# Written-out steps, quartered products and maxima on ScalarE's queue in a twelve-block transformer

## The chip, the cores and the metric

The kernel runs on one core of a Trainium2 chip. The time is the device time of one execution in microseconds (us); the span is what the profile covers of it. PE is TensorE, DVE is VectorE, ACT is ScalarE, POOL is GpSimd, and SP is SyncE, whose queue issued every transfer before the change.

## The reference

Twelve blocks follow each other; each adds its output to the stream and normalises. The change touches the two cross attentions (x0 and x3) and every layer norm.

```python
def _layernorm(x):                      # after each block, over 128 features
    return (x - mean(x)) / sqrt(var(x) + 1e-5)

def _L0_xattn_ref(srcQ, srcK, srcV, mask, Wq, bq, Wk, bk, Wv, bv, Wo, bo):   # 16 heads of 8
    Q = _split_heads(srcQ @ Wq + bq)
    K = _split_heads(srcK @ Wk + bk)
    V = _split_heads(srcV @ Wv + bv)
    scores = jnp.einsum('bhqd,bhkd->bhqk', Q, K)
    scores = jnp.where(mask == 0, jnp.float32(-10000.0), scores)
    attn = jax.nn.softmax(scores, axis=-1)
    out = jnp.einsum('bhqk,bhkd->bhqd', attn, V)
    ...
x = _layernorm(x + _L0_xattn_ref(x, ctx_1024, ctx_1024, mask_Bx1x1xS2_if1, ...))
...
x = _layernorm(x + _L3_xattn_ref(x, ctx_1024, ...))        # the same without mask, scaled
```

There are 8 batches of 100 queries and 1444 keys, all in float32.

## The kernel before, in words

**One stream, five programs.** The blocks a0, x0, f0, m1, x1, f1, a2, x2, f2, a3, x3, f3 run one after another on one core. Each engine has its program written by hand in order; semaphores bind them. The stream `X` is 128 features by 800 columns, handled in two halves of 400.

**A cross attention (x0, x3).** It runs one step per batch, 16 heads in each. Keys, and the score maxima, are split into three bf16 parts, so that bf16 matmuls give exact enough scores. A batch's *operands* `kk` and `qq` lie in one of two buffers; each has two halves of four head pairs (heads 0 to 7 and 8 to 15). Row 98 and up of `qq` hold the negated maxima, so that the second score matmul subtracts them.

In step b the engines do this, head by head:
- PE: `rows_of_queries`, L715, three matmuls (512, 512 and 420 keys) for the *next* batch, whose maxima DVE needs; `rows_of_keys`, L728, twelve matmuls that give the transposed scores of this batch, one head ahead; and after every fourth head `product`, L740, 48 matmuls in fp32 (96 in the trace, two passes each) of the exponentials with the values. In between stand three key pieces of batch b+2 (L686, heads 2 to 4), three value pieces (heads 10 to 12), and two small transposes of maxima (L703, heads 1 and 9).
- DVE: `maximum`, L925, one reduce per bank. It also evicts key pieces (L887 with the mask, L889), value pieces (L899, L901), splits the maxima (L910 to L917), makes the mask (L870, L876) and copies the product out (L994).
- ACT: three exponentials per head (L848), and the first bf16 part of the keys (L830).
- POOL: the other two parts (L805 to L809).
- SP: writes the key parts to memory (`keys_in`, L587), reads them back into the operands (`operand`, L596, L598, with the mask rows L603), the maxima (`maxima`, L610), the next context (L616) and mask (L625).

The scores have one set of banks: the next head's chunk waits for DVE's reduce of the same chunk. The transposed scores wait for ACT's exponential of the head before. Half 0 of an operand is reloaded when the second product of its batch is done, half 1 when the fourth is.

Steps 0 to 5 are a hardware loop of three turns with two steps each (`steps`); 6 and 7 are written out.

**A layer norm.** `norm_pe` (L199, L203), `norm_act` (L209, L212, L216) and `norm_dve` (L225, L230): a matmul with 1/128 gives the mean in all rows, DVE subtracts it, ACT squares, a second matmul gives the variance, ACT takes Ln and Exp (each with its table load), DVE multiplies. There are fourteen of them.

Of the kernel before, what the change touches and what calls it, by code (L numbers as in the profile page):

```python
# [74 lines left out]
def build(nc, x_in, ctx_in, mask0_in, mask2_in, packed_in, expert0_in, expert3_in, stages_in, out):  # L75
    with ExitStack() as scope:
# [12 lines left out]
        for kind, called, totals in (  # L89
# [8 lines left out]
                k=BEFORE + 6 * PIECES_OF_STEP + 6, kf=BEFORE + 6 * PIECES_OF_STEP + 6, split=3 * NB, split_act=3 * NB, kw=16 * NB, o=1 + NB, bc=8,  # L98
# [77 lines left out]

        def half(a, h):
            return a[:, h * HALF:(h + 1) * HALF]
# [15 lines left out]
        def norm_pe(pe, c):  # L194
            for h in range(2):
                pe.wait_ge(sem("ln_row"), 2 * c + h + 1)
                if c == 0 and h == 0:
                    pe.wait_ge(sem("consts"), 2)
                pe.matmul(PS[:, 6 + h, 0:HALF], mean_w[:, :], half(R, h), start=True, stop=True) \  # L199
                    .then_inc(sem("ln_mean"), 1)  # L200
            for h in range(2):
                pe.wait_ge(sem("ln_square"), 2 * c + h + 1)
                pe.matmul(PS[:, 6 + h, 0:HALF], mean_w[:, :], half(SQ, h), start=True, stop=True) \  # L203
                    .then_inc(sem("ln_var"), 1)

        def norm_act(act, c):
            for h in range(2):
                act.wait_ge(sem("ln_centred"), 2 * c + h + 1)
                act.activation(half(SQ, h), half(R, h), ACT.Square).then_inc(sem("ln_square"), 1)  # L209
            for h in range(2):  # L210
                act.wait_ge(sem("ln_var"), 2 * c + h + 1)
                act.activation(half(SQ, h), PS[:, 6 + h, 0:HALF], ACT.Ln, bias=epsc[:, :]).then_inc(sem("ln_log"), 1)  # L212
# [5 lines left out]
        def norm_dve(dve, c, rows, dst=None, affine=None):  # L218
# [34 lines left out]
        class Step:  # L253
# [30 lines left out]


# [295 lines left out]
        q_parts = nc.dram_tensor("q_parts", (3, 128, NB * 2 * S), BF16, kind="Internal").ap()  # L581
        def cross_sync(sp, L, c, masked):
            def keys_in(b, ahead):

                k = b.buf(ahead)
                sync_wait(sp, *at(L, "split", b.n(3, 3 * ahead + 3)))
# [31 lines left out]
            def mask(b, ahead):  # L618
                if masked:

                    if ahead == 3:
                        sync_wait(sp, *at(L, "kf", b.n(PIECES_OF_STEP, BEFORE + PIECES_OF_STEP)))
# [19 lines left out]
            for ahead in range(2):  # L642
# [2084 lines left out]
```

## Time and profile before

| | us |
|---|---|
| median of 3 runs (lowest, highest) | 3185.04 (3181.64, 3185.57) |
| the profiled execution | 3190.35 |
| its span | 3188.6 |
| PE busy | 2442.6 (77%) |
| DVE busy | 1964.0 (62%) |
| ACT busy | 1193.6 (37%) |
| POOL busy | 841.2 (26%) |

The mean granted clock of PE is 0.834 of full speed. Busy shares are means over stages with different limits, so each stage has to be read by itself. x0 lies between about 140 and 650 us, x3 between about 2585 and 3070.

### The profile page before, as it was taken

The page shows a single profiled execution, that of the slowest core. Times are in us where ns is not written, and L with a number is a line of the kernel's source. Part 1 is how long each engine was busy: PE and PEld are TensorE (multiplying, and loading weights), DVE is VectorE, ACT ScalarE, POOL GpSimd, SP SyncE. Part 2 cuts the span into 40 slices and gives each one's busy share as a digit, 9 for nine tenths or more (in the row PEclk, how much of TensorE's full clock was granted, in tenths as well). Part 3 has the DMA queues.
Part 4 walks back from the last instruction along what each step waited for, and adds up shares of the span by engine and source line. Part 5 has one row for each costly group of instructions (what it writes and reads, how often), then busy time and mean ns, then how long its engine had stood idle before and what let it go on. Part 6 is the DMA issues. An engine that isn't in the chain of part 4 may idle for free. (4 is left out here: it accounts for less than half of the span.)

```text
span 3188.6 us, 48725 instructions
## 1 busy us (share of the span) xinstructions
PE 2442.6 (77%) x18012; PEld 1565.8 (49%) x18012; DVE 1964.0 (62%) x3446; ACT 1193.6 (37%) x2004; POOL 841.2 (26%) x581
## 2 busy tenths in 40 slices
PE   6568878875669666798998999999853347898978
PEld 5326556632238454455554555556432224565743
DVE  6656667437842362576766766766448846666728
ACT  2214334633222233453445445533221112443555
POOL 2001001001410122175457435545511000010003
PEclk7658879975579877899999999998976656898979
DMA  1173545130001000000000000000000035545210
GB/s 69 47 121 81 103 83 97 18 124 0 0 19 60 9 0 26 17 16 23 7 17 7 16 23 7 7 14 7 1 37 0 0 68 85 99 81 89 48 69 37
DMA packets 53138, 130.06 MB, mean 41 GB/s; under 512 B 23684, under 2 KB 23684, under 8 KB 51644
## 3 DMA queue, kind: packets, MB, share of 16 engines
q1 hardware_dynamic: 52924, 127.16, 17.9%
q8 instruction: 140, 2.29, 0.3%
q14 instruction: 74, 0.61, 0.1%
HBM read 105.45 MB, written 20.69 MB: 40 GB/s over the span
## 5 line engine op out<-in xcount | busy, mean ns | idle before, releaser
L2462 POOL TENSOR_TENSOR arena<-arena,weights 120x800 f32<-120x800 f32 (+2 forms) x202 | 396.1, 2000 | 350.9 <-ACT weights L2090 350.9
L848 ACT ACTIVATE weights<-ps 120x400 f32<-120x400 f32 (+1 forms) x768 | 328.9, 509 | 390.5 <-PE ps L728 390.2
L1908 PE MATMUL ps<-arena 128*120 128x400 f32 (+2 forms) x832 | 322.6, 511 | 44.3 <-DVE arena L2276 34.5
L715 PE MATMUL ps<-arena 98*100 98x512 bf16 (+3 forms) x768 | 283.6, 438 | 68.9 <-issue 22.0
L1920 PE MATMUL ps<-arena 120*128 120x400 f32 (+2 forms) x832 | 315.9, 504 | 8.7 <-ACT arena L2100 8.7
L2276 DVE SCALAR_TENSOR_TENSOR arena<-ps,arena 120x800 f32<-120x800 f32 (+2 forms) x208 | 217.2, 1046 | 139.6 <-issue 113.8
L925 DVE TENSOR_REDUCE squares<-ps 100x1 f32<-100x512 f32 (+1 forms) x384 | 225.1, 650 | 121.5 <-PE ps L715 112.6
L728 PE MATMUL ps<-arena 101*120 101x100 bf16 (+1 forms) x3072 | 246.7, 232 | 55.7 <-ACT weights L848 29.6
L728 PEld LDWEIGHTS ps<-arena 101*120 101x120 bf16 (+1 forms) x3072 | 233.1, 147 | 96.2 <-ACT weights L848 42.9
L925 DVE TENSOR_REDUCE residual<-ps 100x1 f32<-100x512 f32 (+1 forms) x384 | 223.7, 649 | 54.8 <-PE ps L715 52.5
L805 POOL TENSOR_TENSOR arena<-arena 128x1444 f32<-128x1444 f32 x14 | 40.9, 2925 | 814.8 <-ACT arena L830 814.8
L1908 PEld LDWEIGHTS ps<-arena 128*120 128x120 f32 (+2 forms) x832 | 149.1, 184 | 184.3 <-issue 92.2
L2247 DVE TENSOR_REDUCE arena<-arena 120x16 f32<-120x1024 f32 (+2 forms) x104 | 126.0, 1217 | 176.5 <-ACT arena L2077 176.5
L1920 PEld LDWEIGHTS ps<-arena 120*128 120x128 f32 (+2 forms) x832 | 159.2, 192 | 136.3 <-issue 31.4
L2289 DVE TENSOR_TENSOR weights<-weights,arena 120x800 f32<-120x800 f32 (+2 forms) x176 | 211.7, 1203 | 1.7
L715 PEld LDWEIGHTS ps<-arena 98*100 98x100 bf16 (+1 forms) x768 | 97.6, 135 | 212.1 <-DVE residual L925 86.6
L1888 PE MATMUL ps<-weights,arena 128*120 128x512 f32 (+2 forms) x416 | 194.3, 603 | 4.6 <-DVE weights L2258 3.3
L740 PE MATMUL ps<-weights,arena 121*9 121x100 f32 (+1 forms) x6144 | 170.2, 272 | 12.7 <-issue 11.2
L2100 ACT ACTIVATE arena<-arena 120x800 f32<-120x800 f32 (+2 forms) x208 | 169.6, 859 | 24.6 <-POOL arena L2462 24.6
L740 PEld LDWEIGHTS ps<-weights,arena 121*9 121x9 f32 (+1 forms) x6144 | 150.2, 99 | 37.7 <-issue 29.5
L2077 ACT ACTIVATE arena<-ps 120x1024 f32<-120x1024 f32 (+2 forms) x104 | 106.4, 1023 | 106.7 <-PE ps L1888 106.6
L1341 PE MATMUL ps<-arena,weights 40*128 40x400 f32 x128 | 90.8, 889 | 56.1 <-DVE arena L1487 55.4
(364 smaller groups left out, 3879.8 us busy)
## 6 DMA issues: line engine op xcount, KB each, us to landing
arena<-k_parts SPq DMA_DIRECT2D x192, 180.5 KB
arena<-ctx_in SPq DMA_DIRECT2D x24, 722.0 KB, 6.8
k_parts<-arena SPq DMA_DIRECT2D x16, 1083.0 KB, 4.3
arena<-stages_in SPq DMA_DIRECT2D x18, 512.0 KB, 4.0
arena<-mask_in SPq DMA_DIRECT2D x8, 722.0 KB, 10.2
weights<-ctx_in SPq DMA_DIRECT2D x8, 722.0 KB
weights<-packed_in SPq DMA_DIRECT2D x1, 4826.0 KB, 21.5
arena<-q_parts SPq DMA_DIRECT2D x192, 25.0 KB
```

The costliest lines, as they stand in the source:

```text
L715: pe.matmul(PSF[0:S, CHUNK * first + c0:CHUNK * first + c0 + m], CB["qq"][k][0:phase1, h // 2, (h % 2) * S:(h % 2 + 1) * S], CB["kk"][k][0 ...
L728: mm = pe.matmul(PS[0:m, 3 + g, (t % 4) * S:(t % 4 + 1) * S], CB["kk"][k][0:ROWS, h // 2, t0:t0 + m], CB["qq"][k][0:ROWS, h // 2, (h % 2) ...
L740: mm = pe.matmul(PS[SLOT * q:SLOT * q + VW, 7, g * S:(g + 1) * S], CB["v"][b.buf()][0:m, t, h, :], CB[f"pt_{L}"][0:m, h % RING, t, :], sta ...
L848: act.activation(pt[0:rows, 4 * g:4 * g + 4, :].rearrange("p t s -> p (t s)"), PS[0:rows, 3 + g, 0:4 * S], ACT.Exp).then_inc(of(L, "exp"), ...
L925: dve.tensor_reduce(parts[:, h, j:j + 1], PSF[0:S, CHUNK * first + c0:CHUNK * first + c0 + m], AX, ALU.max) \
L1888: mm = pe.matmul(PS[0:XROWS[t], k + a, :], yt[b % 2][:, XCOL[t]:XCOL[t] + XROWS[t]], B2["wk"][t == LAT][:, 512 * a:512 * a + 512], start=T ...
L1908: mm = pe.matmul(PS[0:XROWS[t], k + a, c:c + UB2], yt[b % 2][:, XCOL[t]:XCOL[t] + XROWS[t]], B2["u"][:, int(t == LAT), a * UB2:(a + 1) * U ...
L1920: mm = pe.matmul(PS[:, a + 2 * (t == LAT), 0:UB2], y[b % 3][0:XROWS[t], t, :], s[0:XROWS[t], pos, a * UB2:(a + 1) * UB2], start=(pos == 0 ...
L2100: act.activation(s[0:m, pos, :], s[0:m, pos, :], ACT.Exp).then_inc(sem("x2_p"), 1)
L2276: dve.scalar_tensor_tensor(s[0:m, pos, :].rearrange("p (h s) -> p h s", h=UH), PSF[0:m, c:c + UW].rearrange("p (h s) -> p h s", h=UH), B2[ ...
L2289: dve.tensor_tensor(rm[0:m], s[0:m, first, :] if j == 0 else rm[0:m], s[0:m, pos, :], ALU.max).then_inc(sem("x2_max"), 1)
L2462: pool.tensor_tensor(a, a, B2["big"][0:XROWS[t]], ALU.subtract).then_inc(sem("x2_sub"), 1)
```

## The change

- *Loop:* the eight steps of x0 and x3 are written out (`written_out`) on PE, ACT, DVE, POOL and SP.
- *Product:* a block of 48 matmuls becomes four parts of 12, one behind each head from head 3 on; the last three parts go into the first heads of the next step, where DVE copies the product out at head 2.
- *Release of operands:* half 0 is reloaded when the transposed scores of heads 0 to 7 are done, half 1 when those of the whole step are.
- *Maxima:* ACT copies them from PSUM (behind its first exponential of heads 2 and 10), POOL splits them, and ACT issues the three transfers into the operand (heads 4 and 13). Before, DVE split them and SP issued them.
- *Keys:* ACT evicts key pieces. In x0 the multiplication with the mask is one POOL instruction over all 1444 columns, and the first part is one ACT instruction ahead of head 7. In x3 ACT also evicts the values.
- *Mask (x0):* for batches 2 and up it is made on POOL.
- *Before the loop:* the first maxima are issued ahead of half 1 of the second operand.
- *Norm:* one matmul with identity minus 1/128 gives the centred rows in PSUM; ACT squares from there and DVE multiplies from there. The Ln table is loaded at the norm's start; six other tables are loaded early.

```diff
@@ norm
-                pe.matmul(PS[:, 6 + h, 0:HALF], mean_w[:, :], half(R, h), start=True, stop=True) \
-                    .then_inc(sem("ln_mean"), 1)
+                pe.matmul(PS[:, 6 + h, 0:HALF], centring, half(R, h), start=True, stop=True) \
+                    .then_inc(sem("ln_centred"), 1)
...
+            act.preload_act_table(ACT.Ln)
             for h in range(2):
                 act.wait_ge(sem("ln_centred"), 2 * c + h + 1)
-                act.activation(half(SQ, h), half(R, h), ACT.Square).then_inc(sem("ln_square"), 1)
+                act.activation(half(SQ, h), PS[:, 6 + h, 0:HALF], ACT.Square).then_inc(sem("ln_square"), 1)
...
-                dve.wait_ge(sem("ln_mean"), 2 * c + h + 1)
-                dve.tensor_tensor(half(R, h), half(R, h), PS[:, 6 + h, 0:HALF], ALU.subtract) \
-                    .then_inc(sem("ln_centred"), 1)
@@ cross_sync
+            keys_in(zero, 1)
+            sp.wait_ge(*at(L, "scores", 1))
+            operand(zero, 1, 0)
             sp.wait_ge(*at(L, "k", 9))
             context(zero, 2)
             mask(zero, 2)
             maxima(zero, 0, 0)
+            sp.wait_ge(*at(L, "scores", 25))
+            operand(zero, 1, 1)
 
             def body(b):
-                n = 0 if b.i is not None else b.k
-                maxima(b, 0, 1)
-                if n + 2 < NB:
+                if b.k and b.k + 1 < NB:
+                    sync_wait(sp, *at(L, "t", b.n(3 * H)))
+                    operand(Step(b.k - 1), 2, 1)
+                if b.k + 2 < NB:
                     keys_in(b, 2)
-                if n + 1 < NB:
-                    maxima(b, 1, 0)
-                if n + 2 < NB:
-                    sync_wait(sp, *at(L, "pv", b.n(4, 2 + 2)))
+                    sync_wait(sp, *at(L, "t", b.n(3 * H, 3 * (H // 2))))
                     operand(b, 2, 0)
-                if n + 3 < NB:
+                if b.k + 3 < NB:
                     sync_wait(sp, *at(L, "k", b.n(PIECES_OF_STEP, BEFORE + PIECES_OF_STEP)))
                     context(b, 3)
                     mask(b, 3)
@@ cross_pe, body
-                    if h % 4 == 3:
-                        product(b, h // 4)
+                    if h >= 3:
+                        product(b, (h - 3) // 4, (h - 3) % 4)
+                    elif b.k:
+                        product(Step(b.k - 1), 3, h + 1)
@@ cross_pool
+            def mask(b, ahead):
+                k = b.buf(ahead)
+                pool.wait_ge(*at(L, "mask", b.n(16, 16 * ahead + 16)))
+                pool.tensor_scalar(CB["m01"], CB["mask"].bitcast(I32), 0.0, 0.0, ALU.is_equal, ALU.is_equal).then_inc(of(L, "m01"), 1)
+                pool.wait_ge(*at(L, "op1", b.n(208, 208 * (ahead - 1))))
+                pool.wait_ge(*at(L, "m01", b.n(1, ahead + 1)))
+                pool.tensor_scalar(CB["mrow"][k][0:2], CB["m01"][0:2], 0.0, wcol("maskab", 0)[0:2], ALU.is_equal, ALU.mult) \
+                    .then_inc(of(L, "mrow"), 1)
...
             def body(b, following, more):
+                split_maxima(b, 0, b.piece(0), 1)
                 if more:
                     split(b, 2)
+                if following:
+                    split_maxima(b, 1, b.piece(4), 0)
+                if masked and b.k + 3 < NB:
+                    mask(b, 3)
@@ cross_act
+            def key_piece(b, n, j):
+                c0, m = KEY_CHUNKS[j]
+                if j == 0:
+                    act.wait_ge(*at(L, "split", splits(b.k + 2, masked)))
+                act.wait_ge(*at(L, "k", n + 1))
+                act.activation(CB["kf"][:, c0:c0 + m], PS[:, 6, 0:m], ACT.Identity, bias=wcol(f"{L}_b", 1) if masked else 0.0) \
+                    .then_inc(of(L, "kf"), 1)
+            def masked_first_part(b):
+                act.wait_ge(*at(L, "split", splits(b.k + 2, masked) + 1))
+                act.wait_ge(*at(L, "kw", b.n(16, 32)))
+                act.activation(CB["kp"][:, 0, :], CB["kf"], ACT.Copy).then_inc(of(L, "split_act"), 3)
+            def maxima_out(b, ahead, n, j):
+                act.wait_ge(*at(L, "k", n + 1))
+                act.wait_ge(*at(L, "mxs", b.n(2, 2 * ahead + j)))
+                act.activation(CB["neg"][0:8], PS[0:8, 6, 0:S], ACT.Copy).then_inc(of(L, "kf"), 1)
+            def maxima_in(b, ahead, half_):
+                act.wait_ge(*at(L, "mxs", b.n(2, 2 * ahead + half_ + 1)))
+                k = b.buf(ahead)
+                for part in range(3):
+                    act.dma_start(CB["qq"][k][MAX_ROW + part:MAX_ROW + part + 1, 4 * half_:4 * half_ + 4, :]
+                                  .rearrange("c a (e n) -> c (a e) n", e=2), CB["mc"][half_][0:8, part, :]) \
+                        .then_inc(of(L, f"mx{half_}"), 16)
...
+                        if h == 2:
+                            maxima_out(b, 0, b.piece(0), 1)
+                        if h == 4:
+                            maxima_in(b, 0, 1)
+                        if following and h == 13:
+                            maxima_in(b, 1, 0)
+                        if more and 3 <= h <= 5:
+                            key_piece(b, b.piece(h - 2), h - 3)
+                            if not masked:
+                                first_part(b, 2, b.piece(h - 2), h - 3)
```

On PE, in a step of x0 before, behind head 11 (a row is line, operation, output from inputs and the shape; `L715` are the next batch's scores, `L728` the transposed ones, `L740` the product):

```order
L728 MATMUL ps<-arena 121x100 x4
L725 REGISTER_ALU
L728 MATMUL ps<-arena 120x100 x4
L725 REGISTER_ALU
L728 MATMUL ps<-arena 120x100 x4
L740 MATMUL ps<-weights,arena 9x100 x48
L714 REGISTER_ALU
L715 MATMUL ps<-arena 100x512
L714 REGISTER_ALU
L715 MATMUL ps<-arena 100x512
```

And now, heads 5 and 6 (`L718`, `L731` and `L744` are the same three in the changed kernel):

```order
L731 MATMUL ps<-arena 121x100 x4
L731 MATMUL ps<-arena 120x100 x8
L744 MATMUL ps<-weights,arena 9x100 x12
L718 MATMUL ps<-arena 100x512 x2
L718 MATMUL ps<-arena 100x420
L731 MATMUL ps<-arena 121x100 x4
L731 MATMUL ps<-arena 120x100 x8
L744 MATMUL ps<-weights,arena 9x100 x12
```

The 48 matmuls of a product are four groups of 12 now, one behind every head, and the register work of the loop is gone.

On POOL, the loop of x0 before, one step of two:

```order
L804 REGISTER_ALU
L805 TENSOR_TENSOR arena<-arena 128x1444
L167 REGISTER_ALU
L807 CAST arena<-arena 128x1444
L808 REGISTER_ALU
L809 TENSOR_TENSOR arena<-arena 128x1444
```

And now, from the end of step 0 to the end of step 1's key parts (`L842` to `L848` split maxima, `L816` and `L819` make the mask, `L827` multiplies the keys with it):

```order
L816 TENSOR_SCALAR arena<-arena 128x1444
L819 TENSOR_SCALAR squares<-arena,weights 2x1444
L842 CAST arena<-arena 8x100
L844 TENSOR_TENSOR arena<-arena 8x100
L846 CAST arena<-arena 8x100
L848 TENSOR_TENSOR arena<-arena 8x100
L827 TENSOR_TENSOR arena<-arena 128x1444
L830 TENSOR_TENSOR arena<-arena 128x1444
L832 CAST arena<-arena 128x1444
L834 TENSOR_TENSOR arena<-arena 128x1444
```

The mask of batch 3 now stands between the key parts of one step and the first split of maxima of the next.

On ACT, heads 3 to 5 of a step of x0 now (`L927` are the exponentials, `L883` the key pieces, `L907` the transfers of the maxima):

```order
L883 ACTIVATE arena<-ps,weights 128x512
L927 ACTIVATE weights<-ps 120x400 x2
L927 ACTIVATE weights<-ps 121x400
L907 DMA arena<-arena 1x8x100 x3
L883 ACTIVATE arena<-ps,weights 128x512
L927 ACTIVATE weights<-ps 120x400 x2
L927 ACTIVATE weights<-ps 121x400
L883 ACTIVATE arena<-ps,weights 128x420
```

The three transfers stand between an exponential and a key piece; before, ACT had neither here, only the first parts (`L830`).

## Rows read from the trace of the kernel before

**Rows 1.** Stretches, one per batch step of x0 (steps 2, 6, 7; sum of all eight):
```profile
core 0: us, PE busy (x) PEld busy (x) DVE busy (x) ACT busy (x) POOL busy (x), PEclk, DMA share, GB/s
...
338.80:396.80 58.00, 46.86 (x659) 34.58 (x660) 36.37 (x69) 22.23 (x51) 7.25 (x3) 0.81 0.44 81
...
557.80:599.50 41.70, 38.86 (x659) 29.75 (x657) 32.11 (x62) 21.01 (x49) 0.00 (x0) 0.96 0.23 34
599.50:627.70 28.20, 26.09 (x556) 21.52 (x553) 1.53 (x5) 19.29 (x46) 0.00 (x0) 0.94 0.01 3
sum 399.40, PE 342.64 PEld 254.73 DVE 251.37 ACT 174.94 POOL 43.47; mean PE 42.83 PEld 31.84 DVE 31.42 ACT 21.87 POOL 5.43
```

**Rows 2.** Stretches, step 5 of x3, and the sum of its eight steps:
```profile
2934.10:2979.40 45.30, 40.68 (x660) 29.36 (x659) 34.17 (x67) 22.08 (x51) 7.25 (x3) 1.00 0.50 83
...
sum 377.50, PE 332.59 PEld 245.48 DVE 239.68 ACT 174.89 POOL 43.48; mean PE 41.57 PEld 30.69 DVE 29.96 ACT 21.86 POOL 5.43
```

**Rows 3.** Timeline of PE behind the loop's back edge in x0, and a stretch:
```profile
345.58 1.36 PE L715 MATMUL ps<-arena 98*100 98x512 bf16 x3 [7.48 <-issue]
...
346.00:350.00 4.00, 4.00 (x27) 3.10 (x26) 3.19 (x6) 1.60 (x4) 0.00 (x0) 0.50 0.76 95
```

**Rows 4.** Timeline in step 6 of x0: start, length, engine, line [idle before]:
```profile
575.68 2.28 PE L740 MATMUL ps<-weights,arena 121*9 121x100 f32 x96
577.89 0.82 PE L715 MATMUL ps<-arena 98*100 98x512 bf16 x3
578.54 0.81 PE L728 MATMUL ps<-arena 101*121 101x100 bf16 x12
579.20 0.91 PE L715 MATMUL ps<-arena 98*100 98x512 bf16 x2
...
570.68 5.68 DVE L925 TENSOR_REDUCE squares<-ps 100x1 f32<-100x420 f32 x10
```

**Rows 5.** Groups by line in x0: busy us, mean ns | idle before:
```profile
L925 DVE TENSOR_REDUCE squares<-ps 100x1 f32<-100x512 f32 (+1 forms) x192 | 112.5, 649 | 61.7 <-PE ps L715 60.7 <-DVE arena L917 0.7
...
L805 POOL TENSOR_TENSOR arena<-arena 128x1444 f32<-128x1444 f32 x6 | 17.6, 2926 | 306.1 <-ACT arena L830 306.1
...
L830 ACT ACTIVATE arena<-arena 128x512 bf16<-128x512 f32 (+1 forms) x18 | 10.9, 604 | 74.5 <-DVE arena L887 74.5
L807 POOL CAST arena<-arena 128x1444 bf16<-128x1444 f32 x6 | 8.3, 1386 | 1.0 <-POOL arena L805 1.0
...
L870 DVE TENSOR_SCALAR arena<-arena 128x1444 f32<-128x1444 int32 x6 | 5.5, 914 | 1.7 <-DMA arena<-mask_in 1.0 <-DVE arena L917 0.7
...
L912 DVE TENSOR_TENSOR arena<-ps,arena 8x100 f32<-8x100 f32 x16 | 4.0, 250 | 0.5
```

**Rows 6.** Timeline of SP in step 2 of x0:
```profile
375.79 0.41 SPq L587 DMA_DIRECT2D k_parts<-arena  x1
380.35 2.04 SPq L610 DMA_DIRECT2D arena<-arena  x3
382.58 0.32 SPq L596 DMA_DIRECT2D arena<-k_parts  x1
...
390.19 0.35 SPq L625 DMA_DIRECT2D arena<-mask_in  x1
```

**Rows 7.** Transfers: busy tenths of 557 to 570 us, and the masks:
```profile
DMA  0026773009686989989889998799987965200000
...
arena<-mask_in SPq DMA_DIRECT2D x8, 722.0 KB, 10.2
```

**Rows 8.** Timeline, PE's first transposed scores in x0 and in x3:
```profile
228.31 0.92 PE L728 MATMUL ps<-arena 101*121 101x100 bf16 x7 [14.16 <-DMA arena<-arena]
...
2670.97 0.82 PE L728 MATMUL ps<-arena 101*121 101x100 bf16 x6 [11.73 <-DMA arena<-arena]
```

**Rows 9.** Timeline of the norm behind a2:
```profile
1212.84 0.57 DVE L225 TENSOR_TENSOR residual<-residual,ps 128x400 f32<-128x400 f32 x1 [0.37 <-PE ps L199]
...
1213.09 1.88 PE L203 MATMUL ps<-squares,mean_w 128*128 128x400 f32 x4 [0.30 <-ACT squares L209]
...
1213.99 1.28 ACT L212 ACT_TABLE_LOAD   x1
```

More of the change, by code:

```diff
@@ L282, in steps, with written_out @@
             body(RUN[1], False, False)
+        def written_out(body):
+            for k in range(NB):
+                body(Step(k), k + 1 < NB, k + 2 < NB)
         def self_buffers():
@@ L641, in cross_sync @@
             mask(zero, 1)
-            for ahead in range(2):
-                keys_in(zero, ahead)
-                for half_ in range(2):
-                    if ahead:
-                        sp.wait_ge(*at(L, "scores", 24 * half_ + 1))
-                    operand(zero, ahead, half_)
+            keys_in(zero, 0)
+            for half_ in range(2):
+                operand(zero, 0, half_)
+            keys_in(zero, 1)
+            sp.wait_ge(*at(L, "scores", 1))
+            operand(zero, 1, 0)
             sp.wait_ge(*at(L, "k", 9))
@@ L666, in body @@
                     mask(b, 3)
-                if n + 2 < NB:
-                    sync_wait(sp, *at(L, "pv", b.n(4, 2 + 4)))
-                    operand(b, 2, 1)
-            with sp.Fori(0, 2) as i:
-                for k in range(2):
-                    body(Step(k, i))
-            for k in range(4, NB):
+            for k in range(NB):
                 body(Step(k))
@@ L781, in body @@
                             values(b, 1, n(h - 5), h - 10)
-                    if h % 4 == 3:
-                        product(b, h // 4)
-            steps(pe, body)
+                    if h >= 3:
+                        product(b, (h - 3) // 4, (h - 3) % 4)
+                    elif b.k:
+                        product(Step(b.k - 1), 3, h + 1)
+                if not following:
+                    for part in range(1, 4):
+                        product(b, 3, part)
+            written_out(body)
             pe.wait_ge(*at(L, "o", 1 + NB))
@@ L804, in split @@
+            def split(b, ahead):
+                n = splits(b.k + ahead, masked)
+                if masked and ahead == 2:
+                    pool.wait_ge(*at(L, "kf", b.piece(3) + 1))
+                    pool.tensor_tensor(CB["kf"], CB["kf"], CB["m01"], ALU.mult).then_inc(of(L, "split"), 1)
+                    n += 1
                 pool.wait_ge(*at(L, "split_act", b.n(3, 3 * ahead + 3)))
                 pool.tensor_tensor(CB["kf"], CB["kf"], CB["kp"][:, 0, :], ALU.subtract).then_inc(of(L, "split"), 1)
-                pool_wait(pool, *at(L, "split", n(1)))
+                pool_wait(pool, *at(L, "split", n + 1))
@@ L840, in body @@
                 for h in range(H):
-                    if more and 3 <= h <= 5:
-                        first_part(b, 2, b.piece(h - 2), h - 3)
+                    if more and masked and h == 7:
+                        masked_first_part(b)
                     pt = CB[f"pt_{L}"][:, h % RING]
@@ L1413, in m1_act @@
             norm_act(act, C_M2)
+            act.preload_act_table(ACT.Gelu)
             for h in range(2):
@@ L1622, in f1_act @@
         def f1_act(act):
+            act.preload_act_table(ACT.Sigmoid)
             for h in range(2):
@@ L2554, in _ @@
             pool.memset(epsc[:, :], LN_EPS).then_inc(sem("consts"), 1)
+            loaded(pool, "ident")
+            pool.wait_ge(sem("consts"), 2)
+            pool.tensor_tensor(centring, ident, mean_w[:, :], ALU.subtract).then_inc(sem("consts"), 1)
             for L, c in LAYERS:
```

103 lines of the change are left out of this document (66 added, 37 removed).

## The prediction, before the changed kernel ran

> **What bounds the kernel now.** I read the slices first, to find the stages, then the table of stretches with one stretch per batch step of the two cross attentions x0 and x3, then the timeline inside a step, then the groups by line. Both cross stages run eight batch steps. The table [rows 1, 2] gives x0 399.4 us and x3 377.5 us, a quarter of the span, and the reader should see that no engine is full: over x0 PE is busy 342.6 us (much of it at a mean clock near 0.8), DVE 251.4, ACT 174.9, POOL 43.5. A step that loads new keys takes 58.0 us in x0 at a granted clock of 0.81 and 45.3 us in x3 at 1.00; step 6 of x0, which loads none, takes 41.7 us; step 7, with no scores to reduce, 28.2 us.
>
> Three things make a step longer than its work. (a) The loop's back edge: PE stands 7.48 us behind it with "issue" as the releaser, and in the stretch after it works at a granted clock of 0.50, the lower of its two levels (1.2 GHz) [rows 3]. It comes twice in x0 and twice in x3. (b) The product of four heads is one block: 96 matmuls in 2.21 us at full clock (start to start, 575.68 to 577.89) [rows 4], in which DVE runs dry. Without it PE needs 0.65 us for a head's three score matmuls and 0.65 us for its twelve transposed ones [rows 4], while DVE needs 0.57 us per reduce, 1.70 us per head (ten in 5.68 us) [rows 4]. (c) DVE does other work in between, the key pieces, the mask at 0.91, the splitting of the maxima at about 0.25 per instruction [rows 5], and PE's next scores wait for the reduce behind it.
>
> **The change, part by part. Pace of PE.** A product becomes four parts of 0.55 us (2.21 / 4), one per head, so a head is 0.65 + 0.65 + 0.55 = 1.85 us of PE against 1.70 of DVE: PE is now the limit, by a little. I take 1.95 with the handoffs. The six pieces of keys and values are fp32 matmuls of about 512 columns each; with 0.22 us for such a bf16 matmul (0.65 / 3) and four times that I put them at 1 us each, 6.1 in all and 3.3 for the values. A step with both is 16 x 1.95 + 6.1 = 37.3 us and step 6 is 34.5 us. DVE's own busy time, 36.4 us a step [rows 1], falls to about 31 (the key pieces, the splitting and in x0 the mask leave it) and no longer matters.
>
> **The loop.** All steps are written out, so (a) goes. In the written-out steps 6 and 7 of before no such gap stands. What is late next is the work itself.
>
> **ACT.** It had 22.2 us a step [rows 1]. It takes the key pieces (three, at about 0.57), the maxima from PSUM, in x3 the value pieces too, and six transfers of maxima. An issue of three took SP 2.04 us (380.35) [rows 6]; on ACT I take 1.9. It stands behind the first exponential of heads 4 and 13, and the other two exponentials of that head, and so PE's transposed scores of the next, queue behind it. Bounds: nothing, if the issue runs beside the engine; 3.8 us a step, if all of it shows. I take 2.5 to 3. One first part over 1444 columns costs about 1.4 us (three of 0.60 less two fixed parts) [rows 5] and in x0 stands ahead of head 7.
>
> **The chain of the next keys.** In x0 the mask is now a multiply on POOL, 2.93 us like the subtract [rows 5]. From the last key piece: 2.93 (multiply), 1.5 (first part), 2.93 + 1.39 + 2.93 + gaps = 7.4 (POOL), 4.7 until the keys are in memory (375.79 to 380.35 and the split's handoff) [rows 6], 10.3 until half an operand has landed (in a stretch of 13 us that holds one such half, the DMA engines are busy from about 1 to 11 us) [rows 7]. That is 26.9 us in x0, 23.9 in x3, and no maxima stand between on SP, which saves the 2 us there. The last key piece falls at 12.8 us into a step at PE's pace (5 heads, two key matmul groups and ACT's extras), about 14 with the transfer at head 4. So x0 could turn in 41 us and x3 in 38 to 39. In x3 that lies beside PE's 37.3 + 2.5 to 3 of ACT; I take 41 us there, mostly PE.
>
> **The wait that takes over in x0.** The mask of batch b+3 is issued behind half an operand and the context. The mask is issued 7.6 us after the first transfer of the half operand (382.58 to 390.19) [rows 6] and lands 10.2 us later [rows 7], so 7.5 us after the operand that starts the next step; since shorter steps keep the queue fuller I take 9. POOL then does mask work of two instructions over 1444 columns and only then the split of the maxima that ACT's transfer at head 4 waits for; behind that transfer on ACT stand key pieces 2 and 3. POOL's mask is not in the trace: its nearest row is the cast of the same length, 1.39 us [rows 5], the lower end DVE's 0.91, the upper the two-input form's 2.93. I take 1.4 each, and 2.4 for four small instructions (between 1.0, DVE's price, and 5.5, the cast's). Cycle: 9 + 2.9 + 2.4 + 1.9 (issue) + 3.5 (key pieces 2 and 3) + 26.9 = 46.6 us per step with keys. With both bounds of POOL 44 to 53.
>
> **Queue order.** Before the loop the first maxima were issued behind both halves of the second operand, the context and mask; PE waited 14.16 us for them in x0 and 11.73 in x3 [rows 8]. They now stand ahead of the second half, one half being ten us of the queue: 9 us less in each stage.
>
> The Trainium skill, "DMA: Bandwidth & Descriptors", section "Issuing engines are not separate DMA queues", says that transfers started by ScalarE, sync or GpSimd share the same 16 DMA engines, and that a second issuer only saves issue time. By it the move of the maxima to ACT is worth SP's 2 us and may be paid back on ACT. The trace does not contradict it: the transfer that PE waited 14 us for [rows 8] was late through the bytes ahead of it. The sum above counts no bandwidth gain either.
>
> **Sum of the steps.** x0: step 0 46.5 (still at half clock at first), five at 46.6, step 6 34.5 + 3.5 for ACT and a slow start = 38, step 7 25 (product parts fit under ACT's 19.3 us of exponentials, [rows 1] has 28.2): 342.5 against 399.4, saves 57. x3: 44 + 5 x 41 + 36.5 + 25 = 310.5 against 377.5, saves 67. Queue order 9 + 9.
>
> **Norms.** The mean and the subtraction become one matmul, and the Ln table is loaded before the first square. DVE's 0.57 goes from the path, and the 1.28 load that stood between square and Ln [rows 9] too; but the second variance matmul, 0.94 us (1.88 for two) [rows 9], then shows, which leaves 0.60 + 0.77, near 1.4 us each. Fourteen norms: 19.6 us. Bounds: 0.6 (the load hidden anyway) and 1.85 (both in full) a norm. The other preloads stand mostly where ACT waits for PE anyway; 2 us in all, bounds 0 and six loads, 7.7.
>
> Total: 57 + 67 + 18 + 19.6 + 2 = 164 us. The profiled execution took 3190.35 us, the median of the runs is 5.3 lower: 3185 - 164, and rounding, gives 3022 us.
>
> **The rivals.** *The mask does not bind.* If the mask lands earlier or POOL is quick, x0 turns in 41 us: 6 x 5.6 = 33 us less, 2990 us. For it: POOL is nearly idle. Against: a mask's 10.2 us is measured, and it is issued later in the step than now.
>
> *ACT is the link.* With the transfers ACT holds up to 30 us of work per step, in bursts at heads 3 to 5 and 10 to 13; each burst stops PE, whose clock then falls as it does after every stop [rows 3]. Four us more in each of the 14 steps that have them: 56, so 3078 us. For it: after the loop's gap PE ran at 0.50. Against: between bursts ACT has a third of its time free.
>
> *Slower than before.* A transfer issue on ACT can block while the queues are full, and the exponentials stand behind it. There are 28 groups of three. It takes 164 / 28 = 5.9 us on top of the 1.9 each to lose all; at 8 on top the time is 3245 us. SP's groups of three took 2.04 us even within a step, hence a small chance.
>
> *The change does nothing in the stages*, since DMA is the limit: an x0 step moves its bytes in 58.0 x 0.44 = 25.5 busy us [rows 1], well below 41, so only the norms would be left: 3164 us. I give it little.
>
> **Numbers.** Forecast 0.48 (its own range 3002 to 3050), mask does not bind 0.20, ACT is the link 0.22, nothing in the stages 0.05, slower 0.05. Faster by over 0.2% (6 us, what a measurement here can tell from no change) is 0.94, within it 0.01, slower 0.05. The range 2975 to 3085 reaches across both neighbours.
>
> **What would show it.** In the profile after: no "issue" gap between steps; PE with 24 product matmuls per head; x0 steps near 46 and x3 steps near 41 us; in x0 POOL's small casts starting after the mask's two instructions, and ACT idle at head 4 until they end; POOL's wait naming the mask transfer; PE waiting for k_parts or mask rows at an x0 step's start; the norm's Ln right behind the matmul. I am wrong if x3's steps are above 45 us, if the x0 steps are as short as x3's, or if the norms give under 1 us each.

## The result and the profile after

| | before | after |
|---|---|---|
| median of the runs (lowest, highest), us | 3185.14 (3181.64, 3185.57) | 3096.68 (3093.91, 3108.30) |
| span of the profiled execution | 3188.6 | 3106.2 |
| PE, DVE, ACT, POOL busy | 2442.6, 1964.0, 1193.6, 841.2 | 2422.0, 1884.4, 1237.6, 957.1 |

The changed kernel takes 0.9732 of the time before (95% interval 0.9705 to 0.9758). It saves 88 us; 164 were forecast, and 3096.7 lies above the range of 2975 to 3085.

A stage lies between the last DVE instructions of two norms. These are the rows of before, timeline, DVE, for a0, x0, a3 and x3:

```profile
138.90 1.06 DVE L230 TENSOR_TENSOR x<-residual,squares 128x400 f32<-128x400 f32 x2 [4.84 <-ACT squares L216]
...
654.66 1.06 DVE L230 TENSOR_TENSOR x<-residual,squares 128x400 f32<-128x400 f32 x2 [4.84 <-ACT squares L216]
...
2586.28 1.06 DVE L230 TENSOR_TENSOR x<-residual,squares 128x400 f32<-128x400 f32 x2 [4.84 <-ACT squares L216]
...
3075.08 1.06 DVE L230 TENSOR_TENSOR x<-residual,squares 128x400 f32<-128x400 f32 x2 [4.84 <-ACT squares L216]
```

And the same four of after:

```profile
136.95 1.05 DVE L229 TENSOR_TENSOR x<-squares,ps 128x400 f32<-128x400 f32 x2 [5.04 <-ACT squares L219]
...
639.44 1.05 DVE L229 TENSOR_TENSOR x<-squares,ps 128x400 f32<-128x400 f32 x2 [5.04 <-ACT squares L219]
...
2556.44 1.05 DVE L229 TENSOR_TENSOR x<-squares,ps 128x400 f32<-128x400 f32 x2 [5.04 <-ACT squares L219]
...
2994.32 1.05 DVE L229 TENSOR_TENSOR x<-squares,ps 128x400 f32<-128x400 f32 x2 [5.04 <-ACT squares L219]
```

Subtract neighbours. x0 went from 515.8 to 502.5 us (saves 13.3; forecast 57 + 9 + 1.4 = 67.4). x3 went from 488.8 to 437.9 (saves 50.9; forecast 67 + 9 + 1.4 = 77.4). All the rest saves 18.2 of the 82.4 us (forecast 18.8). So the miss is 54 us in x0 and 26 in x3. That the rest agrees is partly luck: in the second profile of the same kernel (e12) it saves 30.6.

The stretches of x0 in the profile after, one per step, each ending with the copy of its product (steps 1, 2, 4 and 6); the copy now stands at head 2 of the next step, so steps 0 and 7 don't compare one to one with [rows 1], the others do:

```profile
core 0: us, PE busy (x) PEld busy (x) DVE busy (x) ACT busy (x) POOL busy (x), PEclk, DMA share, GB/s
...
275.20:332.30 57.10, 49.06 (x657) 34.87 (x657) 31.55 (x55) 25.14 (x57) 25.27 (x16) 0.76 0.53 96
332.30:385.70 53.40, 44.98 (x657) 32.79 (x658) 31.65 (x55) 24.02 (x54) 21.20 (x15) 0.84 0.54 98
...
439.70:497.60 57.90, 45.83 (x657) 32.91 (x657) 31.52 (x54) 24.37 (x56) 24.01 (x15) 0.79 0.52 95
...
552.40:588.00 35.60, 35.27 (x642) 27.75 (x642) 26.21 (x45) 21.11 (x50) 2.49 (x8) 0.97 0.01 3
...
sum 396.80, PE 344.48 PEld 253.97 DVE 221.13 ACT 190.98 POOL 138.29; mean PE 43.06 PEld 31.75 DVE 27.64 ACT 23.87 POOL 17.29
```

The same of x3, steps 1, 2, 3 and 5, and the sum of eight:

```profile
2685.10:2726.40 41.30, 39.78 (x657) 29.00 (x657) 29.46 (x51) 26.32 (x60) 9.74 (x11) 1.00 0.62 108
2726.40:2774.40 48.00, 46.06 (x657) 33.05 (x658) 29.50 (x52) 26.13 (x61) 9.74 (x11) 0.86 0.63 99
2774.40:2827.60 53.20, 46.83 (x657) 33.36 (x657) 29.47 (x52) 26.61 (x60) 9.75 (x11) 0.84 0.51 84
...
2869.40:2910.30 40.90, 38.92 (x655) 28.79 (x654) 29.36 (x52) 26.03 (x60) 9.74 (x11) 1.00 0.60 93
...
sum 335.80, PE 317.63 PEld 234.66 DVE 206.46 ACT 201.71 POOL 62.21; mean PE 39.70 PEld 29.33 DVE 25.81 ACT 25.21 POOL 7.78
```

x0's steps with keys take 53 to 58 us, not 46.6. DVE has 31.5 us of work in them, as forecast, but POOL has 19 to 25 where it had 7.25 [rows 1]. In x3 three of five steps take the 41 us that were forecast; two take 48 and 53 at a mean clock near 0.85. Step 6 takes 35.6 (forecast 38). Step 0, which is in the sums and not in the rows, takes 58.1 in x0 and 52.4 in x3, where 46.5 and 44 were forecast.

Steps 1 to 5 of x0 took 54.9 us on the mean before and take 55.4 now: the steps with keys gained nothing there. In x3 they went from 51.1 to 45.0.

**The ring of x0.** The ring is the cycle of waits that comes round once a step and sets its length. One turn in the timeline after, from the scores of one step's head 0 to those of the next:

```profile
373.86 1.44 PE L718 MATMUL ps<-arena 98*100 98x512 bf16 x3 [5.14 <-DMA arena<-residual]
...
379.48 5.09 POOL L816 TENSOR_SCALAR arena<-arena 128x1444 f32<-128x1444 int32 x1 [23.26 <-DMA arena<-mask_in]
...
384.75 5.14 POOL L819 TENSOR_SCALAR squares<-arena,weights 2x1444 bf16<-2x1444 f32 x1 [0.18 <-DMA arena<-residual]
...
389.86 0.26 POOL L842 CAST arena<-arena 8x100 bf16<-8x100 f32 x1
...
391.41 1.97 ACTq L907 DMA_DIRECT2D arena<-arena  x3
393.43 0.69 ACT L883 ACTIVATE arena<-ps,weights 128x512 f32<-128x512 f32 x1 [5.96 <-issue]
...
394.56 0.74 PE L731 MATMUL ps<-arena 101*120 101x100 bf16 x5 [5.02 <-ACT weights L927]
...
397.86 2.74 POOL L827 TENSOR_TENSOR arena<-arena 128x1444 f32<-128x1444 f32 x1 [6.53 <-ACT arena L883]
402.80 2.93 POOL L830 TENSOR_TENSOR arena<-arena 128x1444 f32<-128x1444 f32 x1 [2.20 <-ACT arena L889]
...
410.39 0.39 SPq L595 DMA_DIRECT2D k_parts<-arena  x1
416.62 0.31 SPq L604 DMA_DIRECT2D arena<-k_parts  x1
...
430.15 1.44 PE L718 MATMUL ps<-arena 98*100 98x512 bf16 x3 [2.19 <-DMA arena<-squares]
```

Read it by its starts. The mask lands 5.6 us behind the mask rows that PE waited for (5.2 to 7.4 in the other turns where PE waited), and POOL works on it for 10.4 us. Only then come the small casts, ACT's three issues and key piece 2. Meanwhile ACT stands 5.96 us and PE, behind ACT's exponentials, 5.02 us.

**The slow steps of x3.** ACT's issue of the next batch's first maxima, PE's wait at the end of step 2, and the two stretches around it:

```profile
2750.89 1.98 ACTq L907 DMA_DIRECT2D arena<-arena  x3
...
2759.50 1.40 PE L731 MATMUL ps<-arena 101*121 101x100 bf16 x12 [1.32 <-DMA arena<-arena]
...
2756.00:2762.00 6.00, 4.68 (x77) 3.47 (x76) 3.56 (x7) 2.60 (x6) 0.00 (x0) 0.80 1.07 203
2762.00:2768.00 6.00, 6.00 (x58) 4.42 (x55) 3.45 (x6) 1.86 (x4) 0.00 (x0) 0.50 1.07 117
```

SP began the operand's first half at 2746.3, 4.6 us ahead of these maxima: they land 6.6 us behind the last issue, though they are three transfers of 1.6 KB in another queue. PE stops for 1.3 us and then works at 0.50 until about 2773. One step later the maxima land 11.1 us behind their last issue and the stop is 5.8 us. The same wait stands in the other three steps too, 0.3, 1.2 and 1.2 us long, and there the step's clock stayed at 1.00. So the late maxima cost every step a little; two steps were slow because the clock fell behind the stop, and in one of them because the stop itself was long.

### The profile page after: what moved, and what is told of

Read it like the earlier page. It is cut to its first block and busy times, and to the rows that moved or that the text cites. A ratio compares the mean times of both kernels' runs of the same rounds, so it can differ in the third digit from the quotient of the medians.

```text
span 3106.2 us, 45749 instructions
## 1 busy us (share of the span) xinstructions
PE 2422.0 (78%) x18012; PEld 1553.8 (50%) x18012; DVE 1884.4 (61%) x3229; ACT 1237.6 (40%) x2079; POOL 957.1 (31%) x720
## 5 line engine op out<-in xcount | busy, mean ns | idle before, releaser
L927 ACT ACTIVATE weights<-ps 120x400 f32<-120x400 f32 (+1 forms) x768 | 338.0, 503 | 315.2 <-PE ps L731 300.7
L731 PEld LDWEIGHTS ps<-arena 101*120 101x120 bf16 (+1 forms) x3072 | 240.9, 151 | 114.7 <-ACT weights L927 45.5
L731 PE MATMUL ps<-arena 101*120 101x100 bf16 (+1 forms) x3072 | 250.9, 234 | 59.9 <-ACT weights L927 36.3
L718 PE MATMUL ps<-arena 98*100 98x512 bf16 (+3 forms) x768 | 254.2, 443 | 29.1 <-DMA arena<-residual 16.4
L744 PE MATMUL ps<-weights,arena 121*9 121x100 f32 (+1 forms) x6144 | 195.6, 265 | 0.6 <-ACT weights L927 0.6
L744 PEld LDWEIGHTS ps<-weights,arena 121*9 121x9 f32 (+1 forms) x6144 | 129.2, 94 | 50.3 <-issue 26.4
L718 PEld LDWEIGHTS ps<-arena 98*100 98x100 bf16 (+1 forms) x768 | 87.9, 139 | 131.7 <-issue 51.8
L1433 PE MATMUL ps<-arena,weights 40*128 40x400 f32 x128 | 89.7, 880 | 56.3 <-DVE arena L1583 55.6
L830 POOL TENSOR_TENSOR arena<-arena 128x1444 f32<-128x1444 f32 x14 | 41.0, 2930 | 296.4 <-ACT arena L876 284.9
```

What stands on the lines that cost most here:

```text
L718: pe.matmul(PSF[0:S, CHUNK * first + c0:CHUNK * first + c0 + m], CB["qq"][k][0:phase1, h // 2, (h % 2) * S:(h % 2 + 1) * S], CB["kk"][k][0 ...
L731: mm = pe.matmul(PS[0:m, 3 + g, (t % 4) * S:(t % 4 + 1) * S], CB["kk"][k][0:ROWS, h // 2, t0:t0 + m], CB["qq"][k][0:ROWS, h // 2, (h % 2) ...
L744: mm = pe.matmul(PS[SLOT * q:SLOT * q + VW, 7, g * S:(g + 1) * S], CB["v"][b.buf()][0:m, t, h, :], CB[f"pt_{L}"][0:m, h % RING, t, :], sta ...
L927: act.activation(pt[0:rows, 4 * g:4 * g + 4, :].rearrange("p t s -> p (t s)"), PS[0:rows, 3 + g, 0:4 * S], ACT.Exp).then_inc(of(L, "exp"), ...
```

## The experiments

Twelve kernels ran beside the one before: the changed one, twice, and eleven variants. Each ratio is to the kernel before in the same comparison. "x0" and "x3" are the mean length in us of steps 1 to 5 in the profiled execution. e7 has its numbers in the text: it ran once.

| run | of before (95%) | x0 | x3 |
|---|---|---|---|
| before | 1 | 54.9 | 51.1 |
| changed kernel | 0.9732 (0.9705, 0.9758) | 55.4 | 45.0 |
| again (e12) | 0.9740 (0.9710, 0.9769) | 55.7 | 45.5 |
| mask on DVE (e1) | 0.9636 (0.9587, 0.9684) | 47.6 | 43.3 |
| all maxima by SP (e2) | 0.9647 (0.9603, 0.9691) | 50.1 | 44.2 |
| mask by casts (e3) | 0.9637 (0.9587, 0.9687) | 49.2 | 43.9 |
| mask behind the maxima (e4) | 0.9662 (0.9632, 0.9693) | 48.9 | 44.6 |
| norm alone, on before (e5) | 0.9920 (0.9902, 0.9938) | 55.0 | 49.5 |
| first maxima at head 11 (e6) | 0.9711 (0.9663, 0.9758) | 54.7 | 41.1 |
| e1 and e6 (e8) | 0.9560 (0.9540, 0.9581) | 45.8 | 41.8 |
| and keys on DVE (e9) | 0.9558 (0.9531, 0.9585) | 46.3 | 40.8 |
| e8, second maxima by SP (e10) | 0.9511 (0.9478, 0.9544) | 44.5 | 41.2 |
| e9 and e10, later first parts (e11) | 0.9519 (0.9489, 0.9549) | 48.3 | 41.7 |

**Theory and rivals.** The theory: POOL's mask, mis-priced, sits on x0's ring; x3's slow steps are late maxima. The rivals: ACT with its transfers is the link; POOL is cover and the operands' bytes bind.

**e1.**

```diff
@@ cross_pool, split
                 if masked and ahead == 2:
+                    pool.wait_ge(*at(L, "mrow", b.k + 3))
...
@@ cross_pool, ahead of body and in it
-            if masked:
-                mask(zero, 2)
...
-                if masked and b.k + 3 < NB:
-                    mask(b, 3)
@@ cross_dve
+                    if more and masked and h == 3:
+                        mask(b, 2)
```

> The changed kernel with x0's mask for batches 2 and up made on DVE again (behind the reduces of head 3), POOL only multiplying. If POOL's price for the mask (5.1 us an instruction where I took 1.4) lengthened x0's steps, they fall from about 55.5 us to 44 to 47, PE no longer waits at head 5, and the kernel takes about 3050 us (3040 to 3060). If instead ACT with its transfers is the link, or the transfers of the operand, POOL's work is cover and the steps lose at most 2 us each: 3085 us or more.

Step 4, and PE at its end:

```profile
423.20:469.90 46.70, 42.23 (x657) 30.94 (x656) 33.27 (x57) 24.40 (x56) 12.41 (x12) 0.93 0.59 113
...
459.51 1.20 PE L718 MATMUL ps<-arena 98*100 98x512 bf16 x3 [4.09 <-DMA arena<-residual]
```

As the theory says, and a little less: 47.6 us a step, where 44 to 47 were expected, and a median of 3060.2 us. PE's wait at heads 4 and 5 is nearly gone (1.9 us in four steps); what is left is 4.1 us for the operand's mask rows, which is the ring of the keys: 13.4 us from the operand's first issue (446.15) to here.

**e3.**

```diff
-                pool.tensor_scalar(CB["m01"], CB["mask"].bitcast(I32), 0.0, 0.0, ALU.is_equal, ALU.is_equal).then_inc(of(L, "m01"), 1)
+                pool.tensor_copy(CB["m01"], CB["mask"].bitcast(I32)).then_inc(of(L, "m01"), 1)
...
-                pool.tensor_scalar(CB["mrow"][k][0:2], CB["m01"][0:2], 0.0, wcol("maskab", 0)[0:2], ALU.is_equal, ALU.mult) \
+                pool.tensor_copy(CB["mrow"][k][0:2], CB["m01"][0:2]) \
```

> The changed kernel with POOL's two mask instructions replaced by two casts of the same shapes (the additive rows of the mask are then not those of the reference). If a cast takes 1.4 us from int32 too, this is the kernel that the prediction priced: x0's steps 46 to 49 us, 35 to 40 us less, 3057 to 3062 us. If the cast from int32 is dear (5 us), only one of the two gets cheap and half of it is seen: 3077 us. If POOL's price does not decide, 3090 us or more.

```profile
331.00:380.90 49.90, 45.32 (x657) 32.27 (x657) 31.60 (x55) 24.92 (x57) 15.16 (x14) 0.87 0.57 106
```

The casts took 1.39 and 1.38 us. POOL at the price that the prediction took gives 49.2 us a step, 6.2 less than the changed kernel. So POOL's price is 6.2 of the 8.8 us by which a step missed 46.6; the rest is elsewhere on the ring. The ratio falls by 0.0095, some 30 us, a little short of the 35 to 40 expected.

**e4.** The same work and price, in another place:

```diff
-            if masked:
-                mask(zero, 2)
...
                 split_maxima(b, 0, b.piece(0), 1)
+                if masked and more:
+                    mask(b, 2)
                 if more:
                     split(b, 2)
...
-                if masked and b.k + 3 < NB:
-                    mask(b, 3)
```

> The changed kernel with POOL's mask of the next batch behind the first split of the maxima in place of ahead of it; POOL's work and price stay. If what costs is that ACT's transfers at head 4 wait behind the mask (ACT stood 6.6 us a step there), x0's steps fall to 47 to 50 us and the kernel to about 3060 us. If POOL's 10.2 us of mask are on the ring wherever they stand, since its multiply follows them, the steps stay above 52 us: 3085 us or more.

48.9 us a step: POOL still spends 10.2 us a step on the mask, and nearly all of its cost on the path is gone. The price alone was not the cause: it cost because the maxima stood behind it, and ACT, in order, behind the maxima. The time came to 0.966 rather than the 0.961 expected, and x3's slow steps were there again.

**e2.** SP issues the maxima: the second half's ahead of `keys_in`, the first half's of the next batch ahead of `operand(b, 2, 0)`; ACT issues none.

```diff
@@ cross_sync, body
+                maxima(b, 0, 1)
                 if b.k + 2 < NB:
                     keys_in(b, 2)
+                if b.k + 1 < NB:
+                    maxima(b, 1, 0)
+                if b.k + 2 < NB:
...
@@ cross_act
-                        if h == 4:
-                            maxima_in(b, 0, 1)
-                        if following and h == 13:
-                            maxima_in(b, 1, 0)
```

> The changed kernel with the transfers of the maxima issued by SP again, those of the first half ahead of the next operand's first half. If ACT's issuing is the link (the rival, 4 us a step), 14 steps give back 56 us: 3041 us. If POOL's price is the cause in x0, x0's steps stay at 53 to 57 us. In x3 the two steps of 48 and 53 us, in which PE waited for maxima that were issued behind an operand's transfers, fall to 41: some 10 to 19 us less, 3078 to 3087 us in all.

x0 missed what the theory had expected (53 to 57): it fell to 50.1 with POOL's mask untouched. The mask reaches PE mainly through ACT's wait, as in e4. The median, 3070.0 us, fits neither the rival's 3041 nor the theory's 3078 to 3087. x3 missed its 41 as well: the wait for maxima is gone, but each of steps 1 to 5 ends in a new wait of 1.4 to 3.6 us, for the operand that SP now starts behind the maxima, and three of them took 45.1 to 46.9 us:

```profile
2822.17 1.44 PE L722 MATMUL ps<-arena 96*100 96x512 bf16 x3 [3.19 <-DMA arena<-q_parts]
```

**e6.**

```diff
-                        if following and h == 13:
+                        if following and h == 11:
                             maxima_in(b, 1, 0)
```

> The changed kernel with the transfers of the first half's maxima issued at head 11 instead of 13. If x3's slow steps come from transfers that stand behind the operand's in the queues, they now stand ahead of it and all steps of x3 take about 41 us: 10 to 19 us less in x3. x0 stays as it is, since its maxima wait for POOL's key parts. If the slow steps are the clock's own doing, nothing changes: 3096 us. If ACT then waits for POOL's split at head 11, up to 1 us a step is lost.

The maxima are issued at 2731.3, the operand at 2732.4. The slowest step of x3, and its sum:

```profile
2712.00:2754.70 42.70, 39.91 (x657) 29.17 (x657) 29.47 (x51) 26.02 (x59) 9.74 (x11) 1.00 0.66 107
...
sum 317.90, PE 305.19 PEld 228.17 DVE 206.53 ACT 201.59 POOL 62.20; mean PE 38.15 PEld 28.52 DVE 25.82 ACT 25.20 POOL 7.78
```

18 us less than after, clock 1.00 throughout steps 1 to 5, and PE waits for no maxima in them. The five kernels with this order (e6, e8, e9, e10, e11) have x3 at 40.8 to 41.8 us a step; those that issue at head 13 have 43.3 to 45.5. Its ratio alone would not tell (the intervals overlap); the stage does. Two things changed together: the maxima are issued ahead of the operand, and two heads earlier before PE needs them. No run separates them.

**e7.** POOL's forms by themselves, in POOL's idle time at x3's end:

```diff
...
+                    lambda: pool.tensor_scalar(dst, src, 0.0, None, ALU.is_equal),
+                    lambda: pool.tensor_scalar(dst, src, 0.0, 0.0, ALU.is_equal, ALU.is_equal),
+                    lambda: pool.tensor_scalar(dst, src.bitcast(I32), 0.0, None, ALU.is_equal),
+                    lambda: pool.tensor_scalar(dst, src, 1.0, None, ALU.mult),
+                    lambda: pool.tensor_scalar(dst[0:2], src[0:2], 0.0, wcol("maskab", 0)[0:2], ALU.is_equal, ALU.mult),
+                    lambda: pool.tensor_copy(dst, src.bitcast(I32)),
...
```

> The changed kernel with six POOL instructions over 1444 columns added behind x3's last split, where POOL is idle: a compare with one operation, with two, one with int32 input, a multiply by a constant, the two-operation form on 2 partitions, and a cast from int32. If the form with two operations is what takes 5.1 us, only the second and fifth take it and the others 1.4 to 2.9; if int32 is, the third and sixth; if every such form with a constant does, all but the cast. The 2-partition form takes 5.1 us in any case. The time is that of the changed kernel within 10 us.

```profile
2954.47 3.87 POOL L872 TENSOR_SCALAR arena<-arena 128x1444 f32<-128x1444 f32 x1 [0.20 <-POOL arena L848]
2958.43 5.08 POOL L873 TENSOR_SCALAR arena<-arena 128x1444 f32<-128x1444 f32 x1
2963.59 3.85 POOL L874 TENSOR_SCALAR arena<-arena 128x1444 f32<-128x1444 int32 x1
2967.52 3.88 POOL L875 TENSOR_SCALAR arena<-arena 128x1444 f32<-128x1444 f32 x1
2971.51 5.14 POOL L876 TENSOR_SCALAR arena<-arena,weights 2x1444 f32<-2x1444 f32 x1
2976.72 1.39 POOL L877 CAST arena<-arena 128x1444 f32<-128x1444 int32 x1
```

Neither guess was right alone: the form with a constant costs 3.9 us, its second operation 1.2 more; int32, and how many partitions it has, change nothing. The one execution took 3118.6 us, 18 above the changed kernel's median in the same comparison (e12) rather than within 10; x3 as a stage was as long as after (437.2 against 437.9), so the added work is probably not it, and one run doesn't tell more.

**e5.** The kernel before with the new norm.

> The kernel before with the new norm alone (centring matmul, Ln table ahead of the squares), none of the other table loads moved. Fourteen norms at 1.4 us: 19.6 us less than before, ratio 0.9938. If the load was hidden anyway, 0.6 each: 8 us, ratio 0.9974.

0.9920: 25 us (20 to 31). The 19.6 expected lie at the edge of the interval; the alternative of 8 us is excluded.

**e8, e9, e10, e11.** Combinations.

> Mask on DVE and the first half's maxima issued at head 11, both at once. If the two causes are separate, x0's steps are 46 to 47 us and x3's 40 to 42, and the gains add: 30 + 18 us less than the changed kernel, ratio to before 0.955 to 0.960. If both only pay for the same wait, the ratio stays at 0.963.

> As the one before, and x0's key pieces evicted and masked on DVE piece by piece as in the kernel before, with their first parts on ACT per piece; no multiply on POOL. If x0's ring is now the chain of the keys (last key piece, 2.7 multiply, 1.4 first part, 7.5 POOL, 4.6 to memory, 13.4 operand), 4 us leave it and x0's steps fall from 46.7 to 42.5 to 44 us: 15 to 24 us less, ratio near 0.950. If the mask's landing binds (it comes 5 to 6 us into a step and DVE would stand at head 2), they stay at 46.

> As the kernel with the mask on DVE and the first half's maxima issued on ACT at head 11, but the second half's maxima (head 4) issued by SP ahead of the keys. If ACT's wait for POOL and its three issues ahead of a key piece cost something still, heads 4 and 5 lose 1 to 2 us of stops: 7 to 15 us less, ratio 0.952. If not, it stays at 0.956.

> The same with x0's keys and mask on DVE and the first parts on ACT two heads later, so that ACT no longer stands for a key piece whose mask is late. If ACT's stops of 3 to 4.7 us were what kept x0's steps at 45 to 50 us, they fall to 43 to 44, ratio 0.945 to 0.950. If the ring of the keys grows by the two heads as much, x0's steps stay near 46: 0.953.

> The changed kernel once more, beside the others on the same chip. Both theories expect 0.973 of before, and x0's steps of 53 to 58 us; x3's slow steps may fall elsewhere.

In e8 the gains add, as expected (0.955 to 0.960; 0.9560). e9 takes 4 us off the keys' chain and gains nothing: ACT's first part now waits for DVE's key piece (up to 4.7 us), since the mask is late, and the exponentials stand behind it. e11 moves that first part two heads on; ACT no longer stands for it, and the steps are 48.3: its expectation of 43 to 44 failed, and the rival's (near 46, 0.953) came closer, though the steps are 2.3 us longer than it says. That the keys' chain grew by the two heads is argued, not measured. e10 changes one thing against e8, and its better expectation (7 to 15 us less, 0.952) held, by intervals that just meet:

```diff
 # cross_sync, body, ahead of keys_in(b, 2)
+                maxima(b, 0, 1)
 # cross_act
-                        if h == 4:
-                            maxima_in(b, 0, 1)
```

x0's step 3, and the sums of x0 and of x3:

```profile
367.80:410.20 42.40, 39.14 (x657) 28.85 (x657) 33.25 (x57) 24.33 (x56) 12.41 (x12) 1.00 0.65 125
...
sum 332.20, PE 308.83 PEld 230.58 DVE 231.19 ACT 189.76 POOL 78.23; mean PE 38.60 PEld 28.82 DVE 28.90 ACT 23.72 POOL 9.78
...
sum 311.90, PE 301.62 PEld 225.47 DVE 206.46 ACT 201.56 POOL 62.10; mean PE 37.70 PEld 28.18 DVE 25.81 ACT 25.19 POOL 7.76
```

It is the fastest with e11: median 3028.5 us where before took 3176.4 and the changed kernel 3100.9 in the same comparison. That e11 is as fast with steps of x0 3.8 us longer comes from outside the two stages, where its profiled execution is 21 us shorter than e10's; so a ratio alone does not rank such kernels, and the stage has to be read too. Last came the changed kernel again: 0.9740.

## Why the prediction was wrong

The forecast had the right ring in x0 and mis-sized its terms. The signs that it named are there: POOL's small casts behind the mask's two instructions, ACT standing until they end (5.96 us), PE waiting for mask rows at a step's start. The terms are set against the turn shown above (373.86 to 430.15):

| term of the cycle | forecast | measured |
|---|---|---|
| mask lands behind the operand | 9 | 5.6 |
| **two mask instructions on POOL** | **2.9** | **10.4** |
| four small POOL instructions | 2.4 | 1.6 |
| ACT's three issues | 1.9 | 2.0 |
| key pieces 2 and 3 | 3.5 | 4.4 |
| multiply and first part | 4.4 | 4.9 |
| POOL's key parts | 7.4 | 7.6 |
| keys to memory | 4.7 | 6.2 |
| half an operand | 10.3 | 13.5 |
| sum | 46.6 | 56.3 |

- **The step that failed is POOL's price.** "The upper the two-input form's 2.93" was called an end of the range, but the form with a constant is dearer than the two-input form. The bound came from rows of other operations, and the value was taken from POOL's cheapest. The term measured 10.4 us where 2.9 were taken, and e3 puts its worth at 6.2 us a step, some 31 in five steps, of the 54 by which x0 missed.
- **The operand was timed in an emptier queue.** It took 10.3 us by [rows 7], in a step that moved no context and no mask; it takes 13.1 to 14.1 now in the four turns where PE waited for it. In the turn shown the context, the mask and the other half are issued 8.6 to 9.6 us behind its first transfer. That their bytes hold it up is argued; no run leaves them out. The keys' way to memory was sized right: 6.2 us in this turn, 4.5 to 5.2 in the other four, 4.7 forecast. The mask landed 3.4 us earlier than taken, which took off as much.
- ***The mask does not bind*** was priced at 41; with POOL free of it (e1) the ring of the keys gives 47.6, so that case, too, was too low. Steps of 41 to 43 come in e10, three of five, and once in e8.
- **Step 0** was taken too short in both stages, by 11.6 us in x0 and 8.4 in x3. No experiment was aimed at it, and it stays open.
- ***ACT is the link*** was half right. Its bursts are not the cause (e10 leaves ACT 24.3 us a step at 42 us), and its issue of three costs 2.0 as forecast. But its in-order wait is how POOL's mask reached PE: e2 and e4 take most of that wait away and gain 5.3 and 6.5 us a step with the mask's price unchanged.
- **x3, 41 us a step:** right for three steps. The two slow ones were foreseen by no rival, and the sum took no wait for late maxima. Before, SP issued them 2.2 us ahead of the operand (2753.79 and 2756.00 in the trace before); ACT at head 13 issues them 4.6 us behind its start. e6 removes the wait: 41.1. What the earlier release of half 0 adds to it was not tested.
- **Clock.** The stops cost more than themselves: a step's clock fell to 0.76 to 0.84 in x0 against 1.00 in e10's step 3. "As it does after every stop", as the prediction has it, is too wide: it did not behind the stops of 1.15 and 1.17 us in x3.
- **Queue order** held. PE's first transposed scores start 80.3 us behind a0's norm in x0 (217.24 less 136.95) where it was 89.4, and 76.2 in x3 where it was 84.7: 9.1 and 8.5 us, forecast 9 and 9.
- **Loop and product** held: no "issue" gap of PE in x0's steps 1 to 5, and 24 product matmuls behind each head. At full clock a quarter takes 0.64 us start to start (0.55 taken) and a head 2.04 (406.47 to 408.51; 1.95 taken).
- ***Slower*** did not come: of ACT's 90 transfers the median issue took 0.63 us and the longest 1.24.
- **Norms** held in the sum. The rows after of the norm behind a2:

```profile
1186.53 0.57 DVE L242 TENSOR_TENSOR residual<-ps,x 128x400 f32<-128x400 f32 x1 [2.11 <-PE ps L358]
...
1187.93 1.70 PE L205 MATMUL ps<-squares,mean_w 128*128 128x400 f32 x4
...
1188.80 0.59 ACT L215 ACTIVATE squares<-ps,eps_column 128x400 f32<-128x400 f32 x1 [0.17 <-PE ps L205]
...
1192.14 1.05 DVE L229 TENSOR_TENSOR x<-squares,ps 128x400 f32<-128x400 f32 x2 [5.04 <-ACT squares L219]
```

From the second residual to the end it takes 6.66 us. Before, the end is 1218.25 + 1.06 and the second residual 1211.23, 8.08 us: 1.42 less, as forecast (1.4), with the Ln right behind the matmul and no table load between, as there is in [rows 9]. The parts were otherwise: the variance matmul starts 0.46 us earlier behind the second residual (forecast 0.60) and the Ln ends 0.96 earlier behind the matmul (forecast 0.77, which does not follow from the 1.28 and 0.94 given for it).

- **The other table loads** stay open: the stretch between x0's and x3's stages is 12.5 us shorter in the second profile of the same kernel (e12) than in the first, more than the 2 us in question.
- **Separate queues.** The prediction cited the Trainium skill, "DMA: Bandwidth & Descriptors", section "Issuing engines are not separate DMA queues", for no gain in bandwidth from ACT's queue. The runs agree: in x3 the maxima, from ACT's own queue, landed 6.6 us behind their issue while SP's operand moved, and the DMA share was 1.07. Issued ahead of the operand and earlier (e6), they kept PE waiting no more.

## What to carry to other kernels

Price an instruction from a row of its own form, and where there is none, run it by itself or let the range reach far above the dearest neighbour. When a transfer is moved to a compute engine's queue, write down what that engine will wait for before it may issue, since all its work stands behind that wait. When a small, urgent transfer moves to another queue, look whether it used to be issued ahead of a large one.

## What the runs showed of the hardware

- POOL over 1444 fp32 columns: cast 1.39 us, two-input subtract 2.93, one operation with a constant 3.87, two operations 5.08; 2 partitions cost as much as 128.
- PE's granted clock was 0.50, the lower of its two levels, behind a stop of 1.3 us (2759.50) as behind one of 5.1 us (373.86), and in e12 soon behind one of 1.4 us (2847.44); behind stops of 1.15 and 1.17 us (2860.68, 2902.31) it stayed at 1.00. Ahead of 2759.50 it was 1.00 with PE busy 12.3 of 12.4 us.
- Three transfers of 1.6 KB on ACT's queue landed 6.6 and 11.1 us behind their last issue while SP's operand moved.
- The same kernel spreads from 3084.9 to 3108.3 us over ten executions on two occasions; of x3's steps, 2 and 3 were slow in one of the two profiles and 3 and 4 in the other.
